# First edge sum in two float32r products, and a first stage with one-group loops

### What does this kernel compute?

```python
def _L0_gnn_ref(feat, W_self, W_neigh, src, dst):
    h_self = feat @ W_self
    h_neigh = feat @ W_neigh
    h_sparse = _maxk(h_neigh, 32)
    msg = h_sparse[src]
    summed = segment_sum(msg, dst, num_segments=n)
    deg = segment_sum(ones, dst, num_segments=n)
    return h_self + summed / maximum(deg, 1.0)[:, None]
...
x = x + _L0_gnn_ref(_layernorm(x), W_self, W_neigh, src, dst)
x = x + _L0_ffn_ref(_layernorm(x), ...)     # gates by softmax; W1, relu, W2, relu, Wo for 8 experts
x = x + _L1_gnn_ref(_layernorm(x), edge_weight, ...)
x = x + _L1_ffn_ref(_layernorm(x), ...)     # one of 8 experts for each node
```

### Which lines change?

Each kept row is now stored as two halves of a 2 KB row: first the rest (kept minus its rounded value), then the rounded value in float32r. The gather of the first edge sum fetches both; TensorE multiplies the selection matrix, now float32r, with the rounded half and the ones (258 columns) and with the rest (256 columns), both float32r. The first stage is rewritten for loops over single groups: a ring of four x groups with one load each, x added to the self half by a product with the identity on TensorE, the largest values read from PSUM, the rounded part made on ScalarE and the rest on GpSimd. The zero stores of `expert_rows` move to the second edge sum, on ScalarE's queue. In the dense stage the second normed tile and its transpose share the buffers of the first, with waits for it.

```diff
-            "kept": dram("kept_rows", (nodes, D)),
+            "kept": dram("kept_rows", (nodes, 2 * D)),
...
-        x = sb("a_x", [SUB, 2, PER, D])
+        XRING = 4
+        x = sb("a_x", [SUB, XRING, PER, D])
...
-        kept = sb("a_kept", [SUB, 2, PER, D])
-        xs = sb("a_xs", [SUB, PER, D])
+        kept = sb("a_kept", [SUB, PER, D])
+        parts = sb("a_kept_parts", [SUB, PER, 2, D], F32R)
         w = sb("a_w", [128, KD, 2 * D])
-        raw = sb("a_raw", [128, KD, D])
+        raw = sb("a_raw", [128, 2, KD, D])
...
+                def load_x(g):
+
+                    apart(sp, x_in, (g - 1) * 16, S["started"])
+                    apart(sp, hp_done, (g - (XRING - 1)) * PER, S["started"])
+                    sp.dma_start(half(x, g), rows_of(A["x"], g)).then_inc(x_in, 16)
 
...
+                def store_xs(g):
+
+                    apart(sp, h_done, g * PER + 2 * PER, S["started"])
+                    apart(sp, xs_out, g * 16, S["started"])
+                    sp.dma_start(rows_of(M["xs"], g), half(h, g)[:, :, 0:D]).then_inc(xs_out, 16)
+
+                def store_kept(g, n):
+
+                    apart(sp, kept_out[n], g * 16, S["started"])
+                    apart(sp, low_done, g * PER + (2 * n + 2), S["started"])
+                    sp.dma_start(rows_of(M["kept"], g, 2 * n, 2), parts[:, 2 * n:2 * n + 2, :, :].bitcast(F32).rearrange("p j n d -> p j (n d)")).then_inc(kept_out[n], 16)
+
+                def group(g, m, more=True):
                     if more:
-                        load_x(g + 1, 1 - n)
+                        load_x(g + 2)
+                    if m is not None:
+                        load_raw(g + 1, m)
+                    store_xs(g - 1)
+                    if not isinstance(g, int) or g > 1:
+                        store_kept(g - 2, 1)
                     zero_sums(g)
-                    zero_slots(g)
-                    for j in range(PER):
-                        store_kept(1 - n, g * PER + (j - PER), j)
-
-                sp.sem_inc(rest_done, 1)
-                for m in range(len(names)):
-                    each_group(sp, m, lambda g, n: group(g, n, m, True), lambda g, n: group(g, n, m, False))
+                    store_kept(g - 1, 0)
...
+                def take_h(g, j):
+
+                    act.wait_ge(hp_done, g * PER + (j + 1))
+                    if not isinstance(g, int):
+                        apart(act, kept_done, (g - 2) * PER + (j + 1), S["started"])
+                        if j == 0:
+                            apart(act, xs_out, (g - 1) * 16, S["started"])
+                    nc.scalar.activation(slot_of(h, g, j), hp[j][0:SUB, :], ACT.Copy).then_inc(h_done, 1)
+
+                def high_part(g, j):
+
+                    act.wait_ge(kept_done, g * PER + (j + 1))
+                    apart(act, kept_out[j // 2], g * 16, S["started"])
+                    nc.scalar.activation(parts[:, j, 1, :], kept[:, j, :], ACT.Copy).then_inc(high_done, 1)
...
-                        for k in range(KD):
-                            last = nc.tensor.matmul(hp[j % 2][0:SUB, :], xT[:, j, k, :], w[:, k, :], start=k == 0, stop=k == KD - 1)
-                        last.then_inc(hp_done, 1)
+                        pe.wait_ge(left_done, g * OF_GROUP + (j // 2 * 2 * ROUNDS + j % 2 + 1))
+                        nc.tensor.matmul(hp[j][0:SUB, :], xT[:, j, 0, :], w[:, 0, :], start=True, stop=False)
+                        nc.tensor.matmul(hp[j][0:SUB, 0:D], T["ident"][0:SUB, 0:SUB], slot_of(x, g, j), start=False, stop=False)
+                        nc.tensor.matmul(hp[j][0:SUB, :], xT[:, j, 1, :], w[:, 1, :], start=False, stop=True).then_inc(hp_done, 1)
...
-                def add_self(g, n, j):
-                    pool.wait_ge(h_done, g * PER + j + 3)
-
-                    pool.wait_ge(xs_out[j], g * 16)
-                    nc.gpsimd.tensor_tensor(xs[:, j, :], x[:, n, j, :], h[:, n, j, 0:D], ALU.add).then_inc(x_free, 1)
...
+                def low_part(g, j):
+
+                    apart(pool, high_done, g * PER + (j + 1), S["started"])
+                    apart(pool, kept_out[j // 2], g * 16, S["started"])
+                    nc.gpsimd.tensor_tensor(parts[:, j, 0, :], kept[:, j, :], parts[:, j, 1, :], ALU.subtract).then_inc(low_done, 1)
+
+                def group(g, m):
+                    if not isinstance(g, int):
+                        low_part(g - 2, 2)
+                        low_part(g - 2, 3)
+                    keep(g - 1, 0)
+                    keep(g - 1, 1)
+                    low_part(g - 1, 0)
+                    low_part(g - 1, 1)
+                    apart(pool, first_done, g, S["started"])
+                    nc.gpsimd.tensor_tensor(piece_of(W[names[m]][1], expert_of(g, m)), half(raw, g), piece_of(W[names[m]][0], expert_of(g, m)), ALU.subtract).then_inc(rest_done, 1)
+                    keep(g - 1, 2)
+                    keep(g - 1, 3)
...
+                        nc.vector.max(top[:, j, :], left[:, j, :] if r else hp[j][0:SUB, D:2 * D]).then_inc(top_done, 1)
...
+                def group(g, more=True):
+                    largest(g - 1, 0, 0)
+                    norm(g)
+                    for r in range(1, ROUNDS):
+                        largest(g - 1, 0, r)
+                    for r in range(ROUNDS):
+                        largest(g - 1, 1, r)
+                    if more:
+                        statistics(g + 1)
...
-            nc.gpsimd.indirect_dma_start(out=rows[:, j, 0:D], out_offset=None, in_=table,
+            nc.gpsimd.indirect_dma_start(out=rows[:, j, 0:2 * D].bitcast(F32), out_offset=None, in_=table,
                                          in_offset=bass.IndirectOffsetOnAxis(ap=index[:, parity, j:j + 1], axis=0)).then_inc(rows_in[j], 16)
...
-            nc.tensor.matmul(bank, sel[:, j, :], rows[:, j, :], start=j == 0, stop=j == CH - 1 and not onto).then_inc(rows_used, 1)
-        if onto:
-            ident, so_far, loaded, summed = onto
-            pe.wait_ge(loaded, q * 16 + 16)
-            nc.tensor.matmul(bank, ident, so_far, start=False, stop=True).then_inc(summed, 1)
+            nc.tensor.matmul(bank, sel[:, j, :], rows[:, j, D:], start=j == 0, stop=False)
+            nc.tensor.matmul(bank[:, 0:D], sel[:, j, :], rows[:, j, 0:D], start=False, stop=j == CH - 1).then_inc(rows_used, 1)
...
-        rows = sb("b_rows", [128, CH, D + 1])
+        rows = sb("b_rows", [128, CH, 2 * D + 2], F32R)
+        ones = sb("b_ones", [128, 2])
         at_base = sb("b_at_base", [128, WIN])
-        sel = sb("b_sel", [128, CH, WIN])
+        sel = sb("b_sel", [128, CH, WIN], F32R)
         win = sb("b_win", [128, D + 1])
...
-        xl = sb("b_xl", [SUB, PER, D])
-        xlT = sb("b_xlT", [128, KD, GRP])
+        xl = xn
+        xlT = xnT
...
                 def take_xnT(g):
+                    if not isinstance(g, int) or g > 1:
+
+                        apart(act, pr_ps_done, g * PER - PER, S["started"])
                     for k in range(KD):
...
+                def zero_slots(n):
+                    rows = M["buf"][bass.ds(n * ZERO, ZERO) if not isinstance(n, int) else slice(n * ZERO, n * ZERO + ZERO), :]
+                    act.dma_start(rows.rearrange("(p j) c -> p (j c)", j=4), zeros[:, :]).then_inc(zeroed, 16)
+
+                act.wait_ge(zeros_set, 1)
+                for n in range(G, zero_chunks):
+                    zero_slots(n)
                 with act.Fori(0, G) as g:
+                    zero_slots(g)
                     need = act.value_load(column_of(T["need"], g), min_val=1, max_val=NB)
```

More of the change, by code:

```diff
@@ L254, in first_linear @@
         kept_done = sem("a_kept_done")
-        kept_out = [[sem(f"a_kept_out{n}_{j}") for j in range(PER)] for n in range(2)]
-        xs_out = [sem(f"a_xs_out{j}") for j in range(PER)]
+        high_done = sem("a_kept_high_done")
+        low_done = sem("a_kept_low_done")
+        kept_out = [sem(f"a_kept_out{n}") for n in range(PER // 2)]
+        xs_out = sem("a_xs_out")
         raw_in = sem("a_raw_in")
@@ L271, in first_linear @@
         ROUNDS = TOPK // 8
-        ZERO = 128 * 4
         PLANNED = 8
-        zero_chunks = E1 * P.slots // ZERO
-        assert zero_chunks * ZERO == E1 * P.slots and zero_chunks >= G
+        OF_GROUP = PER * ROUNDS
         def piece_of(matrix, e):
@@ L284, in expert_of, with rows_of, replaced, groups_of @@
             return nc.s_assert_within(g - (1 + m * E0), 0, E0 - 1, skip_runtime_bounds_check_because="the group is one of this matrix")
[L286 to L309, removed]
+        def rows_of(dram, g, first=0, count=PER):
+            at = g * GRP + first * SUB
+            return dram[slice(at, at + count * SUB) if isinstance(g, int) else bass.ds(at, count * SUB), :].rearrange("(j p) d -> p j d", p=SUB)
+        def replaced(g, j, r):
+            return g * OF_GROUP + (OF_GROUP + j // 2 * 2 * ROUNDS + 2 * r + j % 2 + 1)
+        def groups_of(engine, m, body, first=1, last=G):
```

(104 more changed lines are left out.)

144 lines of the change are left out of this document (53 added, 91 removed).

### Where does the old version spend its time?

The page is one execution under the profiler, slowest core; times in us unless marked ns, Lnnn a source line. Parts: engine busy times, 40 slices in busy tenths (PEclk is TensorE's granted clock), DMA queues, the critical chain, the costliest instruction groups (busy, mean ns, idle before and its releaser), DMA issues. The chain is left out here.

```text
span 6985.6 us, 109847 instructions
## 1 busy us (share of the span) xinstructions
PE 5159.7 (74%) x24068; PEld 4059.7 (58%) x24069; DVE 3391.4 (49%) x9183; ACT 2051.0 (29%) x3664; POOL 4323.4 (62%) x4452
## 2 busy tenths in 40 slices
PE   5454799999898999989989555555555555446998
PEld 2122677777777777777777344444444444335998
DVE  6572455545455555455545233333233233686675
ACT  2220343444443444434445000000000000344665
POOL 4445666566665665656651677777777777564554
PEclk7776899999999999999999777777777777556999
DMA  4334344344343443433431444444444444563221
GB/s 135 124 133 118 93 103 108 98 101 109 99 106 98 101 109 100 106 101 100 108 98 50 130 137 136 137 137 137 137 139 137 133 139 137 155 168 109 78 65 40
DMA packets 456766, 794.08 MB, mean 114 GB/s; under 512 B 85501, under 2 KB 322495, under 8 KB 456556
## 3 DMA queue, kind: packets, MB, share of 16 engines
q0 software_dynamic: 212096, 505.03, 28.3%
q1 hardware_dynamic: 231835, 274.37, 12.4%
q10 hardware_dynamic: 12625, 12.80, 0.6%
HBM read 594.17 MB, written 199.97 MB: 114 GB/s over the span
## 5 line engine op out<-in xcount | busy, mean ns | idle before, releaser
L667 POOL DMA_INDIRECT b_rows<-kept_rows,b_index x1664 | 1729.0, 1039 | 1173.6 <-PE b_sum_ps L737 721.3
L1469 POOL DMA_INDIRECT c_rows<-rel_rows,c_index x1664 | 1579.1, 949 | 661.5 <-issue 488.9
L1494 PE MATMUL c_sum_ps<-c_rows,c_sel 128*128 128x256 f32 x3328 | 1195.7, 523 | 883.3 <-DMA c_rows<-rel_rows,c_index 710.2
L1494 PEld LDWEIGHTS c_sum_ps<-c_rows,c_sel 128*128 128x128 f32 x3328 | 832.0, 262 | 1241.2 <-issue 661.6
L737 PE MATMUL b_sum_ps<-b_rows,b_sel 128*128 128x257 f32 x3328 | 928.7, 426 | 285.9 <-DVE b_sel L784 147.1
L737 PEld LDWEIGHTS b_sum_ps<-b_rows,b_sel 128*128 128x128 f32 x3328 | 665.6, 209 | 515.7 <-DMA b_rows<-kept_rows,b_index 208.6
L1163 ACT ACTIVATE b_h_part<-b_h_ps,b_shift,b_g 128x500 fp32r<-128x500 f32 x800 | 613.9, 767 | 1099.9 <-PE b_h_ps L991 1099.9
L1307 DVE TENSOR_TENSOR b_h_part<-b_h_full,b_h_part 128x500 fp32r<-128x500 f32 x800 | 530.8, 678 | 421.3 <-ACT b_h_full L1163 416.4
L1535 DVE TENSOR_TENSOR c_win<-c_sum_ps,c_so_far 128x256 f32<-128x256 f32 x208 | 88.2, 424 | 1301.6 <-PE c_sum_ps L1494 1295.1
L1023 PE MATMUL b_y_ps<-first_of_Wo,b_h_part 128*128 128x256 f32 x3200 | 644.5, 294 | 21.4 <-DVE b_h_part L1307 17.8
L1299 DVE SCALAR_TENSOR_TENSOR b_acc<-b_y_ps,b_gate,b_acc 125x256 f32 (+1 forms) x800 | 349.4, 479 | 608.2 <-PE b_y_ps L1023 606.9
(11 more groups left out here) (247 smaller groups left out, 8070.2 us busy)
## 6 DMA issues: line engine op xcount, KB each, us to landing
sum<-b_win POOLq DMA_DIRECT2D x208, 128.5 KB
b_rows<-kept_rows,b_index POOLq DMA_INDIRECT x1664, 2.9
c_rows<-rel_rows,c_index POOLq DMA_INDIRECT x1664, 2.8
c_so_far<-sum SPq DMA_DIRECT2D x208, 128.0 KB, 2.3
sum<-c_win SPq DMA_DIRECT2D x208, 128.0 KB
expert_rows<-a_zeros SPq DMA_DIRECT2D x32, 520.0 KB
f_w<-in_L_ffn_w POOLq DMA_DIRECT2D x16, 1024.0 KB, 8.3
f_rows<-expert_rows SPq DMA_DIRECT2D x49, 260.0 KB
```

The source lines that it names most:

```text
L667: nc.gpsimd.indirect_dma_start(out=rows[:, j, 0:D], out_offset=None, in_=table, in_offset=bass.IndirectOffsetOnAxis(ap=index[:, parity, j: ...
L1469: nc.gpsimd.indirect_dma_start(out=rows[:, r, j, :], out_offset=None, in_=M["rel"], in_offset=bass.IndirectOffsetOnAxis(ap=index[:, r, j:j ...
L1494: nc.tensor.matmul(sum_ps[:, r % 2, 0:D], sel[:, r % 2, j, :], rows[:, r, j, :], start=j == 0, stop=j == CH - 1).then_inc(rows_used, 1)
```

### What were the times without the change?

| | before |
|---|---|
| time, median of 3 (range) | 6993.98 us (6992.69 to 7000.02) |
| the profiled execution's own time | 6987.14 us |
| its span | 6985.6 us |
| busy in the span: TensorE, VectorE, ScalarE, GpSimd | 5159.7, 3391.4, 2051.0, 4323.4 us |
| stretch 300 to 500 us (first stage): TensorE, VectorE, GpSimd busy; clock; DMA share | 106.77, 138.05, 94.23 us of 200; 0.73; 0.38 |
| stretch 1,000 to 2,000 us (dense stage) | 917.69, 518.38, 624.85 us of 1,000; 0.96; 0.41 |
| stretch 4,000 to 5,000 us (second edge sum) | 577.70, 321.18, 756.94 us of 1,000; 0.76; 0.48 |

### What was expected?

TensorE was taken to pace the dense stage and VectorE the first stage. From 6994 us, minus 240 (dense stage), minus 110 (first stage), plus 15 (second edge sum) gave 6659, forecast as 6,660 us, between 6,550 and 6,790.

### What happened to the run time?

Slower: a run takes 1.9% more time than it did.

The changed kernel takes 7134.19 us (median of 4 runs, 7104.75 to 7144.82) against 6997.0 us for the kernel before (4 runs): a ratio of 1.019, 95% interval 1.0157 to 1.0222. It is slower, by about 137 us.

The account below looks back on a forecast made before the run.

Parts of the forecast that it names:

- forecast 240 us less: Dense stage: 335 us of TensorE products spared, less 95 us given back for the longer landing of wider rows.
- The first half of the reasoning: Dense stage: two float32r products make 0.22 us a chunk against 0.425, sparing TensorE 335 us over 1,664 chunks.
- only 2 us of slack are left: Dense stage: TensorE's demand of 13.5 us a block set against GpSimd's about 11.5 us a block of eight gathers.
- 95 of the 335 us saved: Dense stage: estimated part of the spared TensorE time that would not arrive, as gathered rows grow to 2 KB.
- forecast 110 us less: First stage: a ring of four with whole-group x loads removes VectorE's idling behind late loads; 110 us taken.
- The wait for x on VectorE: First stage: VectorE idles 102.1 us in the window's 21 groups behind late x loads; the new ring takes it away.
- the forecast had 121: First stage: VectorE's 102.1 us of idling scaled by 25/21 to all groups, 121 us, of which 110 were taken.
- forecast 15 us more: Second edge sum: 32 moved zero stores of 520 KB add 15 us, mostly from the seven issued at its start.
- forecast 0: Dense stage: aliasing the normed tiles adds only waits on work long done, 0 us.
- The way to slower: Gathers: a 2 KB row takes GpSimd 2.1 us, not 1.045; total about 7,890 us; slower by over 0.2% had 0.06.

### Why was the prediction wrong?

The forecast was 6,660 us (6,550 to 6,790), the measured time 7134.19 us. The main cause of the slowdown is the width of the kept rows, 2 KB in place of 1 KB: with everything else of the change kept and rows of 1 KB (the second product of each chunk then multiplies zeros), the kernel took 6860.8 us, 1.9% faster than before, so the width costs 273 us. It costs in two places, and by two mechanisms.

**The dense stage: forecast 240 us less, measured 119.0 us more (3275.3 to 3394.3).** The first half of the reasoning held. A chunk in two float32r products costs TensorE about 0.24 us (they start 0.12 us apart) where the float32 product took 0.425; the forecast had 0.22. GpSimd's time for a gather did not grow with the row (1.045 us before, 0.99 after). The step that failed is that TensorE's demand "drops to 13.5 us a block while landing gets longer, so only 2 us of slack are left", for which 95 of the 335 us saved were given back: the slack was taken against the 11.5 us that GpSimd needs to issue a block, and the landing was named but not added. There is room for one block of gathered rows; the gathers of a block start only when half of the block ahead is multiplied, and the last one must still land before the new block can be finished. GpSimd's work for a block and the landing together are an estimated 14.4 us before (11.4 and 3.0) and 14.9 after (11.1 and 3.8), more than the 13.5 of TensorE's demand. A block came every 15.0 us before and every 15.7 after; the estimate leaves out the time in which the first half is multiplied, and is no full account of the turn. So before the change the loop, and not only TensorE at 92% busy, was already close to setting the pace.

The spans from the first gather of the first edge sum to the first of the second, in us, with TensorE's busy and idle time in them and its granted clock as a part of full speed, of five kernels:

| kernel | dense stage | TensorE busy | idle | clock |
|---|---|---|---|---|
| before | 3275.3 | 2925.6 | 349.7 | 0.94 |
| changed | 3394.3 | 2798.1 | 596.2 | 0.87 |
| rows of 1 KB | 3240.2 | 2745.4 | 494.8 | 0.89 |
| second product left out, rows of 2 KB | 3358.6 | 2656.3 | 702.3 | 0.84 |
| room for two blocks of 2 KB rows | 2945.7 | 2557.9 | 387.8 | 0.92 |

With rows of 1 KB and the two cheap products the stage gained 35 us on before and TensorE idled 145 us more. With the second product left out, 196 us of products fewer (an estimate), at most 38 us were gained on the changed kernel. With room for two blocks of 2 KB rows, the same bytes and the same number of products (that kernel has no room for the rest of Wo and reads the rest of W2 in its place), the stage took 449 us less than in the changed kernel and 330 less than before, and the kernel 6676.4 us. There TensorE waited 11.9 us in 2,000 for rows, where the changed kernel waited 201.2, and a gather landed in 5.1 us. The DMA engines could carry the wider rows; the ring could not hide them. That the 330 us are close to the 335 forecast for the products is partly luck: this kernel has also lost the 134.7 us for which TensorE waited for rows before the change, and other waits have grown.

Waiting has a second price, which the prediction put at nothing. The granted clock is lower where TensorE idles more, in the same order in all five kernels, and not by the form of the products, since the last four run float32r products for the edges. What it costs can be read from the products of the small networks, which the change does not touch: from one start to the next, leaving out every place where TensorE idled over 0.15 us, 10,851 of them took 1,992 us before, 2,111 in the changed kernel, 2,082 with rows of 1 KB, and 1,987 (10,824 of them) with room for two blocks. So these products alone took an estimated 118 us more after the change, as much as the stage lost; TensorE's new waits, 246 us, used up what the cheaper edge products had saved. That the waits bring the clock down is argued from the order in the table; no run changes the one without the other.

**The first stage: forecast 110 us less, measured 15.8 us more (first gather at 583.9, then 599.7 us), which is within the 19 us by which kernels with the same first stage differ.** The wait for x on VectorE did go, from 102.1 us to none between 100 and 650 us. (Those rows cover 20 groups, 80 tiles of 4 to a group, and not 21; the wait in all 25 was 127.9 us, the forecast had 121.) With kept rows of 1 KB the first gather came at 475.7 us, 108 us sooner than before. That is close to the 110 forecast for the new loops, but the zero stores of `expert_rows` also left this stage, and no run separates the two. The step that failed is a missing term: the sum has nothing for the stores of the kept rows, which double from 500 to 1,000 KB a group. All transfers together did not grow, since 520 KB a group of zero stores left: 45.22 MB from 100 to 450 us before, 42.38 MB after. But those had 128 partitions, and the kept rows have 125. The transfers of 125 partitions run on five of the 16 engines, so five nearly full engines are a DMA share of 0.31, and the stage showed 0.35. The packets of the changed kernel run five at once for 67% of the time and six for 18%; when ScalarE got a second buffer for the split rows it waited for other transfers and the first gather stayed at 600.2 us; when the zero stores of the sums went to another queue it came at 594.2 us; when the same zero stores were cut for 128 partitions it came at 537.6 us. Only the last takes load off the five engines. Of its 502 KB a group, 11/16 leave them, 345 KB; the 500 KB that narrow rows save gave 124 us, so 345 KB would give an estimated 86 us, and 62 were measured, each with the scatter of 19 us.

The page "DMA: Bandwidth & Descriptors" of the Trainium skill, section "Why a DMA increments its semaphore by 16 and not by 1", states that a transfer is spread over the largest number of engines, at most 16, that divides the slowest dimension of both its source and its destination. By that rule 125 rows go to five engines and 128 to 16, and the trace agrees: five packets at once, and 62 us from the cut for 128 partitions. The same page, section "Issuing engines are not separate DMA queues", says that transfers issued by different engines end up on the same 16 DMA engines; this agrees too, with 594.2 us after the move to ScalarE's queue, in the range of 580.7 to 599.7 us that the unchanged first stage shows.

**The second edge sum: forecast 15 us more, measured 0.1 us more (2084.7 to 2084.8).** The 32 zero stores that moved there cost nothing that shows: GpSimd's gathers kept their pace (median 0.946 us in both), and TensorE's wait for rows rose only from 710.2 to 729.0 us.

**The normed tiles that share buffers: forecast 0.** They are in the kernel with room for two blocks as well, whose dense stage is 330 us under that of before; no cost shows, and no run puts them back.

**The rest:** the column statistics, routing and experts took 22.8 us more in the profiled execution. The other changed kernels show 1045.0 to 1065.2 us there against 1041.7 before, with the same code, so part of it is scatter; what it is was not found.

**The way to slower** that the forecast named, twice the time on GpSimd for a 2 KB row, is not what happened: a gather took it 0.99 us. The right rival stood in the trace of the kernel before: from 1,000 to 3,000 us GpSimd waited 462.8 us for TensorE to free the rows while TensorE waited 78.9 us for them.

### What carries over to other kernels?

Where a producer and a consumer share a ring, compare the pace of the consumer with the whole turn of the ring (release, issue and landing), not with the issue alone; two engines that wait for each other are the sign, and here more room turned the saving into time. Make the ring deeper before widening what goes through it. A slower stage can also come from work that was not touched, run at a lower clock. And a DMA share of 0.35 can be a full one: look at how many partitions the transfers have, and cut them so that all engines take part.

### What did the runs show of the hardware?

- An indirect gather of 128 rows costs GpSimd the same for rows of 1 KB and 2 KB (median 0.951 and 0.947 us), and lands only 0.8 us later (3.0 and 3.8 us). With room for two blocks it lands after 5.1 us, at 194 GB/s in all.
- With most transfers of 125 partitions, the first stage had five packets in flight for 67% of the time and moved 118 GB/s from 300 to 500 us; a burst of stores of 128 partitions, from 550 to 560 us in the kernel before, shows all engines busy and 371 GB/s. That is an estimated 24 and 23 GB/s for an engine (118/5 and 371/16).
- Over the dense stage the granted clock was 0.94, 0.92, 0.89, 0.87 and 0.84 in kernels where TensorE idled 349.7, 387.8, 494.8, 596.2 and 702.3 us of 2,946 to 3,394. The same products of the small networks took 1,992 us at 0.94 and 2,111 at 0.87.
